# Single-batch attention steps: folding the 128 rows of the weighted sum to 64 and taking the column sum with one matmul behind the out-projection

## The chip, the cores and the metric

One Trainium2 chip, 8 cores on two dies (cores 0 to 3 and 4 to 7). Every core runs the same program on two of the 16 batches and never talks to another core. The metric is the device time of the slowest core, in microseconds (us). Durations are quoted from one profiled execution of the kernel before, on its slowest core (core 3).

## The reference, cut to what matters

A transformer layer with adaptive layer norm: attention, then a mixture of low-rank experts. Only the attention matters here:

```python
scores = jnp.einsum('bhqd,bhkd->bhqk', q, k) / jnp.sqrt(jnp.float32(D_HEAD))
probs = jax.nn.softmax(scores, axis=-1)
values = jnp.einsum('bhqk,bhkd->bhkd', probs, v)
values = values.transpose(0, 2, 1, 3).reshape(b, s, N_HEADS * D_HEAD)
out = jnp.einsum('bsf,fh->bsh', values, w_o)
```

The third line sums the probabilities over the queries alone: each value row k is multiplied by the column sum of the softmax over all 256 queries. So there is no product of probabilities and values; what is wanted of a head is one number for each key, spread to all 128 channels.

## The kernel before, in words

**Tiling.** There are 16 heads of 128 channels and two batches of 256 tokens in each core. Heads 0 to 7 are done for both batches in one step (steps 0 to 7, `FULL` = 8); heads 8 to 15 are done for batch 0 (steps 8 to 15) and then for batch 1 (steps 16 to 23), one batch a step: the single-batch steps, 16 of them (`TAIL` = 8 for each batch, `STEPS`, line 50). Behind step 23 comes a tail in which the feed-forward tiles start, and then 14 feed-forward tiles that run mostly on TensorE (PE). All products are made of two-part operands: a high part (fp32r, "hi") and the rest ("lo"). A product of two split operands is three matmuls (`three_pass`, lines 137 to 141).

**One single-batch step i, by engine.** Each engine has its own list of instructions, written out by hand, and takes them in that order; semaphores carry the rest.

- PE (loop at line 765): `scores(i)` (6 matmuls; waits until the exponentials of step i-1 are done, line 540), `project(i+2)` (12), `column_sums(i-1)` (2 matmuls with a matrix of ones, lines 559 and 560: high part, then low part), `project_values(i-1)` (6), `project_out(i-2)` (6, waits for both parts of the values of step i-2).
- ScalarE (ACT, loop at line 993): `split_pair_hi(i+1)` (line 907, queries and keys of the next step), `split_values_hi(i-2)` (line 892), two `exponentials(i)` (line 901), `copy_column_sums(i-1)` out of PSUM (line 912), `split_wsum_hi(i)` (line 918, waits for the weighted sum of this step), and then the high part of a piece of weights (`split_hi`, line 878): two pieces in steps 8 and 9, one each in steps 11 to 14, 16 and 17, none in the others.
- VectorE (DVE, loop at line 1364): `weigh_values(i-2)` (line 1173: values times column sums; waits for `copy_column_sums(i-2)`), `maximum(i)` (line 1151), `split_pair_lo(i+1)` (line 1144), `split_values_lo(i-2)` (line 1177, up to step 18; GpSimd does it from step 19), and at the end `weigh_rows(i)`: a reciprocal (1159), the first 128 queries times it (`half_sum`, 1162), and the second 128 queries times theirs plus that (`wsum`, 1166). So `wsum` holds the sum of query q and query q+128, on 128 partitions, and PE has only to sum over partitions.
- GpSimd (POOL, loop at line 1544): `split_wsum_lo(i)` (line 1491: wsum less its high part), then the low part of the weight pieces (line 1482), and from step 19 `split_values_lo(i-2)` ahead of these.

From step 18 on the steps also carry the beginning of batch 0's feed-forward part: `residual(0)` (line 1188, step 18), `statistics2(0)` (line 1194, step 19) and `normalise2(0)`, `modulate2(0)`, the router and `routing` (steps 20 to 23), and in step 23 a load of ScalarE's function table (line 1023).

**Behind step 23** ACT copies the masks (line 940), splits the values of step 22, copies the last column sums and splits the masked low-rank inputs; PE turns the masks, does `up_base(0, 0)`, `column_sums(23)`, the last value and out-projections and the first `up_lora`.

What sets the order around the change is these written-out lists alone: no planner, and no DMA of the change's own.

Of the kernel before, what the change touches and what calls it, by code (L numbers as in the profile page):

```python
# [6 lines left out]
F32 = mybir.dt.float32  # L7
# [7 lines left out]
P = 128  # L15
# [163 lines left out]
def layer_kernel(nc, x_tok, x_chan, c_chan, mod_first, mod_rest, heads, ffn, router_w, out):  # L179
    with ExitStack() as ctx:  # L180
# [36 lines left out]
        probs = work.sb("probs", [P, NB, QT, S])  # L217
        half, wsum = work.sb("half_sum", [P, NB, S]), work.sb("wsum", [P, NB, S])
        wsum_hi, wsum_lo = work.sb("wsum_hi", [P, TOK], F32R), work.sb("wsum_lo", [P, TOK], F32R)
        colsum, values = work.sb("colsum", [P, TOK]), work.sb("values", [P, TOK])  # L220
        values_hi, values_lo = work.sb("values_hi", [P, TOK], F32R), work.sb("values_lo", [P, TOK], F32R)
        work.again()
# [100 lines left out]
        scores_ready, negmax_ready, probs_ready = sem("scores_ready"), sem("negmax_ready"), sem("probs_ready")  # L323
        rinv_ready, half_ready, wsum_ready = sem("rinv_ready"), sem("half_ready"), sem("wsum_ready")
        wsum_hi_ready, wsum_lo_ready = sem("wsum_hi_ready"), sem("wsum_lo_ready")
        c_ready, c_copied = sem("colsum_ready"), sem("colsum_copied")
        v_ready, values_ready = sem("v_ready"), sem("values_ready")
        values_hi_ready, values_lo_ready, o_ready = sem("values_hi_ready"), sem("values_lo_ready"), sem("o_ready")
# [24 lines left out]
        def columns(i):  # L353

            _, b, n = STEPS[i]
            return slice(b * S, (b + n) * S)

        def pair_half(i, j):

# [105 lines left out]
        def _(pe):  # L465
# [87 lines left out]
            def column_sums(i):  # L553

                pe.wait_ge(wsum_hi_ready, i + 1)
                pe.wait_ge(wsum_lo_ready, i + 1)
                at_least(pe, c_copied, i)
                cols = columns(i)
                nc.tensor.matmul(ps_c[:, cols], ones_r[:], wsum_hi[:, cols], start=True, stop=False)
                nc.tensor.matmul(ps_c[:, cols], ones_r[:], wsum_lo[:, cols], start=False, stop=True).then_inc(c_ready, 1)  # L560

# [203 lines left out]
            for i in range(NSTEPS):  # L765
                if i < FULL - 1:
                    for b in range(NB):
                        scores(i, [b])
                        project(i + 1, [b])
                else:  # L770
                    scores(i)
                    for n in PROJECTED[i]:
                        project(n)
                if i == LAST_STEP_OF[0] + 5:
                    turn_normalised(0)
                if i == LAST_STEP_OF[0] + 6:
                    router(0)
                if i == LAST_STEP_OF[0] + 8:
                    lora_a(0, 0)
                    lora_a(0, 1)  # L780
                if i >= 1:
                    column_sums(i - 1)
                if i < 2:
                    modulation(1, w_rest, MOD_TILES[i + 1])
                if i >= 2:
                    project_values(i - 1)
                    project_out(i - 2)
                if i == LAST_STEP_OF[0] + 3:
                    turn_residual(0)
            turn_masks(0)  # L790
# [66 lines left out]
        def _(act):  # L857
# [51 lines left out]
            def copy_column_sums(i):  # L909
                act.wait_ge(c_ready, i + 1)  # L910
                at_least(act, values_ready, i)
                nc.scalar.copy(colsum[:, columns(i)], ps_c[:, columns(i)]).then_inc(c_copied, 1)

            def split_wsum_hi(i):
                act.wait_ge(wsum_ready, BATCHES_BEFORE[i + 1])
                at_least(act, c_ready, i)
                flat = wsum[:].rearrange("p j s -> p (j s)")
                nc.scalar.copy(wsum_hi[:, columns(i)], flat[:, columns(i)]).then_inc(wsum_hi_ready, 1)  # L918
# [73 lines left out]
            split_hi(("vo", 1))  # L992
            for i in range(NSTEPS):
                todo = PIECES_OF_STEP[i]
                for n in SPLIT_EARLY[i]:
                    split_pair_hi(n, batches(n)[0])
                if 0 < i < FULL:
                    for piece in todo[:1]:
                        split_hi(piece)
                if i >= 2:  # L1000
                    split_values_hi(i - 2)
                if i == LAST_STEP_OF[0] + 7:
                    split_h2_hi(0)
                first, *others = batches(i)
                exponentials(i, first)
                for n in SPLIT_LATE[i]:
                    split_pair_hi(n, batches(n)[0])
                if i == 0:
                    split_hi(todo[0])
                for j in others:  # L1010
                    exponentials(i, j)
                for n in SPLIT_LATE[i]:
                    if n < FULL:
                        split_pair_hi(n, 1)
                if i >= 1:
                    copy_column_sums(i - 1)
                if i == LAST_STEP_OF[0] + 5:
                    modulate2(0)
                if i == LAST_STEP_OF[0] + 8:
                    tanh_of_gap(0)  # L1020

                    act.wait_ge(tanh_ready, 1)
                    nc.scalar.activation(table_probe[:], tanh_gap[:], ACT.Silu).then_inc(probe_ready, 1)
                late = todo[1:] if i < FULL else todo
                if i >= FULL:
                    split_wsum_hi(i)
                for piece in late[:2]:
                    split_hi(piece)
                if i < FULL:
                    split_wsum_hi(i)  # L1030
                for piece in late[2:]:
                    split_hi(piece)
            copy_masks(0, [0])
            split_values_hi(NSTEPS - 2)
            copy_masks(0, [1])
# [54 lines left out]
        def _(dve):  # L1090
# [63 lines left out]
            def weigh_rows(i, j):  # L1154

                n = BATCHES_BEFORE[i] + j - STEPS[i][1]
                rows = slice(j * QT, (j + 1) * QT)
                dve.wait_ge(probs_ready, QT * (n + 1))
                nc.vector.reciprocal(rinv[:, rows], rowsum[:, rows]).then_inc(rinv_ready, 1)
                dve.wait_ge(rinv_ready, n + 1)  # L1160
                share = first_probs(i, j) if i < FULL else half[:, j, :]
                nc.vector.tensor_scalar(share, first_probs(i, j), rinv[:, j * QT:j * QT + 1], None, ALU.mult).then_inc(half_ready, 1)

                at_least(dve, wsum_lo_ready, i)
                dve.wait_ge(half_ready, n + 1)
                nc.vector.scalar_tensor_tensor(wsum[:, j, :], probs[:, j, 1, :], rinv[:, j * QT + 1:j * QT + 2], share,  # L1166
                                               ALU.mult, ALU.add).then_inc(wsum_ready, 1)
# [310 lines left out]
        def _(pool):  # L1478
# [5 lines left out]
            def split_h2_lo(q):  # L1484
                pool.wait_ge(h2_hi_ready, q + 1)
                nc.gpsimd.tensor_tensor(h2_lo[q][:], h2_32[:], h2_hi[q][:].bitcast(F32), ALU.subtract).then_inc(h2_lo_ready, 1)

            def split_wsum_lo(i):
                pool.wait_ge(wsum_hi_ready, i + 1)
                flat = wsum[:].rearrange("p j s -> p (j s)")  # L1490
# [53 lines left out]
            for i in range(NSTEPS):  # L1544
# [5 lines left out]
                    split_h2_lo(0)  # L1550
                    spread_first_choice(0)
                if i >= FULL:
                    split_wsum_lo(i)
                left = [] if i >= FULL else PIECES_OF_STEP[i][2 if i == FULL - 2 else 3:]
                for piece in PIECES_OF_STEP[i][:len(PIECES_OF_STEP[i]) - len(left)]:
                    split_lo(piece)
# [96 lines left out]
```

## Time and profile before

| What | us |
|---|---|
| median of the runs of before (3: 250.16 to 250.34) | 250.22 |
| the profiled execution, its own time | 250.32 |
| its span on the slowest core (core 3), first to last instruction | 248.5 |
| spans of all eight cores | 246.9 to 248.5 |
| PE busy | 242.3 |
| DVE, ACT, POOL busy | 173.7, 148.9, 140.5 |

How to read it: the profiled execution takes 250.32 us, of which 248.5 are its span; the 1.8 us around it belong to no instruction. "Busy" of PE counts overlapped matmuls once; each matmul of 256 columns is shown with some 0.28 us, but the next one starts 0.12 us later, so the distance of starts is the price of a matmul in a full stream. Likewise an instruction of ACT, DVE or POOL is shown with its full length, and the next one on the same engine may start before it ends.

### The profile page before, as it was taken

What the parts mean: (1) busy time and instruction counts of PE and PEld (TensorE: products, weight loads), DVE (VectorE), ACT (ScalarE), POOL (GpSimd) and SP (SyncE); (2) the same over time, 40 slices, a digit from 0 to 9 for tenths busy, and PEclk for the clock granted to TensorE, in tenths of its full rate; (3) what the DMA queues carried; (4) which work ended last, traced back from release to release, by engine and by line L of the source; (5) the groups of instructions that cost most, each with busy time, mean ns of one, the idle gap of its engine ahead of it and who ended that gap; (6) DMA issues with size and microseconds to landing.
All of it is one profiled execution on the core that took longest, in us unless ns stands there. A gap on an engine that the chain in (4) does not pass through costs nothing.

```text
span 248.5 us, 5349 instructions; the slowest of 8 cores (246.9 to 248.5 us)
## 1 busy us (share of the span) xinstructions
PE 242.3 (98%) x1934; PEld 236.2 (95%) x1934; DVE 173.7 (70%) x388; ACT 148.9 (60%) x396; POOL 140.5 (57%) x152
## 2 busy tenths in 40 slices
PE   7899999999999999999999999999999999999995
PEld 7789989999989999999999989999999999999994
DVE  1576788786777668878887985889746685333394
ACT  2196888888787676867667686744455333333331
POOL 1435597887867563543444528798957844333320
PEclk9999999888999999999999999999999999999999
DMA  6899534345044000210200000222200001000001
GB/s 126 255 301 301 204 96 140 110 158 179 0 171 170 3 1 0 87 66 22 84 3 0 1 3 0 85 88 87 84 3 0 0 3 44 3 0 4 1 0 42
DMA packets 5786, 18.17 MB, mean 73 GB/s; under 512 B 896, under 2 KB 1408, under 8 KB 5632
## 3 DMA queue, kind: packets, MB, share of 16 engines
q1 hardware_dynamic: 5616, 17.84, 22.4%
q8 instruction: 15, 0.25, 0.4%
q14 instruction: 11, 0.09, 0.1%
q10 hardware_dynamic: 144, 0.00, 0.0%
HBM read 17.31 MB, written 0.52 MB: 72 GB/s over the span
## 4 chain that ended last, share of the span: by engine, by line
PE 90%; DVE 4%; DMA 2%; issue 1%; ACT 1%; POOL 0%; SPq 0%; DVEq 0%
PE ps_s L139 6%; PE ps_s L141 6%; PE ps_s L140 6%; PE ps_o L139 6%; PE ps_o L141 5%; PE ps_o L140 5%; PE ps_k L139 5%; PE ps_q L139 5%; PE ps_q L141 5%; PE ps_q L140 5%; PE ps_k L141 5%; PE ps_k L140 5%; PE ps_v L139 4%; PE ps_v L140 4%; PE ps_v L141 4%; DMA x_sb<-x_tok 2%
## 5 line engine op out<-in xcount | busy, mean ns | idle before, releaser
L1491 POOL TENSOR_TENSOR wsum_lo<-wsum,wsum_hi 128x256 fp32r<-128x256 f32 (+1 forms) x24 | 22.2, 924 | 36.3 <-ACT wsum_hi L918 36.3
L1151 DVE TENSOR_REDUCE negmax<-ps_s 128x2 f32<-128x512 f32 x32 | 21.9, 688 | 15.1 <-PE ps_s L141 14.9
L1482 POOL TENSOR_TENSOR qk_lo<-raw_chunk,qk_hi 128x512 fp32r<-128x512 f32 x16 | 20.6, 1289 | 12.0 <-ACT qk_hi L878 12.0
L918 ACT CAST wsum_hi<-wsum 128x256 fp32r<-128x256 f32 (+1 forms) x24 | 11.5, 477 | 23.1 <-DVE wsum L1166 23.0
L1521 POOL TENSOR_TENSOR first_weighted<-glu,weightT 128x256 f32<-128x256 f32 x14 | 10.8, 771 | 25.4 <-DVE glu L1280 25.4
L901 ACT ACTIVATE probs<-ps_s,negmax 128x256 f32<-128x256 f32 x48 | 22.5, 474 | 2.7 <-DVE negmax L1151 2.6
L1482 POOL TENSOR_TENSOR vo_lo<-raw_chunk,vo_hi 128x512 fp32r<-128x512 f32 x16 | 20.6, 1288 | 2.8 <-ACT vo_hi L878 2.8
L1482 POOL TENSOR_TENSOR late_lo<-raw_chunk,late_hi 128x512 fp32r<-128x512 f32 x14 | 19.3, 1389 | 1.1 <-DVE chosen_by_rank L1245 1.1
L139 PE MATMUL ps_s<-pair_hi 128*128 128x256 f32 x64 | 18.8, 293 | 0.0
L141 PE MATMUL ps_s<-pair_hi,pair_lo 128*128 128x256 f32 x64 | 18.3, 285 | 0.0
L140 PE MATMUL ps_s<-pair_lo,pair_hi 128*128 128x256 f32 x64 | 18.2, 285 | 0.0
L139 PE MATMUL ps_o<-values_hi,vo_hi 128*128 128x256 f32 x64 | 18.1, 283 | 0.0
L141 PE MATMUL ps_o<-values_hi,vo_lo 128*128 128x256 f32 x64 | 17.9, 280 | 0.0
L140 PE MATMUL ps_o<-values_lo,vo_hi 128*128 128x256 f32 x64 | 17.9, 280 | 0.0
L141 PE MATMUL ps_k<-h_hi,qk_lo 128*128 128x256 f32 x60 | 17.0, 284 | 0.0
L141 PE MATMUL ps_q<-h_hi,qk_lo 128*128 128x256 f32 x60 | 17.0, 284 | 0.0
L140 PE MATMUL ps_k<-h_lo,qk_hi 128*128 128x256 f32 x60 | 17.0, 283 | 0.0
L140 PE MATMUL ps_q<-h_lo,qk_hi 128*128 128x256 f32 x60 | 17.0, 283 | 0.0
L139 PE MATMUL ps_q<-h_hi,qk_hi 128*128 128x256 f32 x60 | 17.0, 283 | 0.0
L139 PE MATMUL ps_k<-h_hi,qk_hi 128*128 128x256 f32 x60 | 17.0, 283 | 0.0
L967 ACT CAST v_hi<-second_weighted 128x256 fp32r<-128x256 f32 x14 | 5.7, 406 | 18.7 <-POOL second_weighted L1521 18.3
L139 PE MATMUL ps_o<-v_hi,late_hi 128*128 128x256 f32 x54 | 15.6, 289 | 0.0
(323 smaller groups left out, 1016.6 us busy)
## 6 DMA issues: line engine op xcount, KB each, us to landing
raw_chunk<-heads SPq DMA_DIRECT2D x15, 512.0 KB, 5.7
raw_chunk<-ffn SPq DMA_DIRECT2D x12, 512.0 KB, 3.4
mod_rest_sb<-mod_rest SPq DMA_DIRECT2D x1, 1024.0 KB, 9.1
x_sb<-x_tok SPq DMA_DIRECT2D x2, 256.0 KB, 5.2
mod_first_sb<-mod_first SPq DMA_DIRECT2D x1, 512.0 KB, 7.1
raw_chunk<-heads SPq DMA_DIRECT2D x2, 256.0 KB, 6.1
x2T<-x_chan SPq DMA_DIRECT2D x1, 512.0 KB, 10.9
yT<-y_out SPq DMA_DIRECT2D x4, 128.0 KB, 1.8
```

Source lines behind the costliest of these rows:

```text
L139: nc.tensor.matmul(out, w_hi, x_hi, start=first, stop=False, **kw)
L140: nc.tensor.matmul(out, w_hi, x_lo, start=False, stop=False, **kw)
L141: return nc.tensor.matmul(out, w_lo, x_hi, start=False, stop=last, **kw)
L901: nc.scalar.activation(target, score_bank(i, j)[:, t * S:(t + 1) * S], ACT.Exp, bias=negmax[:, n:n + 1], accum_out=rowsum[:, n:n + 1]).the ...
L918: nc.scalar.copy(wsum_hi[:, columns(i)], flat[:, columns(i)]).then_inc(wsum_hi_ready, 1)
L967: nc.scalar.copy(v_places_of(b, f, k)[0][:], src[:]).then_inc(v_hi_ready[k], 1)
L1151: nc.vector.tensor_reduce(negmax[:, j * QT:(j + 1) * QT], score_bank(i, j)[:].rearrange("p (q s) -> p q s", q=QT), AX.X, ALU.max, negate=T ...
L1482: nc.gpsimd.tensor_tensor(lo, source, hi.bitcast(F32), ALU.subtract).then_inc(w_lo_ready, 1)
L1491: nc.gpsimd.tensor_tensor(wsum_lo[:, columns(i)], flat[:, columns(i)], wsum_hi[:, columns(i)].bitcast(F32), ALU.subtract).then_inc(wsum_lo ...
L1521: nc.gpsimd.tensor_tensor(target[:], glu[k][:], weightT[b][:, k, :], ALU.mult).then_inc(weighted[k], 1)
```

## The change

In the single-batch steps the 128 partitions of `wsum` are folded to 64 ahead of the matmul: ACT copies partitions 64 to 127 down to partitions 0 to 63 (`lower_upper_half`), POOL adds the two halves (`fold_wsum`), ACT rounds the folded sum to its high part into partitions 0 to 63 of a tile (`split_folded_hi`), POOL writes the low part into partitions 64 to 127 of the same tile (`split_folded_lo`). One matmul with ones then sums all 128 partitions, high and low parts together. The matmul is moved from ahead of `project_values` to behind `project_out`; the copy of the column sums out of PSUM moves from behind the exponentials of its step to the head of the next step's list on ACT. Steps 0 to 7 stay as they are.

```diff
+        halves = [wsum_hi[:, r * S:(r + 1) * S] for r in range(2)]
...
+        def upper(i):
+            return half[0:P // 2, 1 - STEPS[i][1], :]
+        def folded(i):
+            return wsum[0:P // 2, 1 - STEPS[i][1], :]
...
             def column_sums(i):
                 at_least(pe, c_copied, i)
                 cols = columns(i)
+                if i >= FULL:
+                    nc.tensor.matmul(ps_c[:, cols], ones_r[:], halves[i % 2], start=True, stop=True).then_inc(c_ready, 1)
+                    return
                 nc.tensor.matmul(ps_c[:, cols], ones_r[:], wsum_hi[:, cols], start=True, stop=False)
...
-                if i >= 1:
+                if 1 <= i <= FULL:
                     column_sums(i - 1)
...
                 if i >= 2:
                     project_values(i - 1)
                     project_out(i - 2)
+                if i > FULL:
+                    column_sums(i - 1)
...
+            def lower_upper_half(i):
+                act.wait_ge(wsum_ready, BATCHES_BEFORE[i + 1])
+                act.wait_ge(c_ready, FULL)
+                at_least(act, folded_ready, i - FULL)
+                nc.scalar.copy(upper(i), wsum[P // 2:P, STEPS[i][1], :]).then_inc(upper_ready, 1)
+            def split_folded_hi(i):
+                act.wait_ge(folded_ready, i - FULL + 1)
+                act.wait_ge(c_ready, max(i - 1, FULL))
+                nc.scalar.copy(halves[i % 2][0:P // 2, :], folded(i)).then_inc(wsum_hi_ready, 1)
...
             for i in range(NSTEPS):
                 todo = PIECES_OF_STEP[i]
+                if i > FULL + 1:
+                    copy_column_sums(i - 2)
                 for n in SPLIT_EARLY[i]:
                     split_pair_hi(n, batches(n)[0])
+                if i > FULL:
+                    split_folded_hi(i - 1)
...
-                if i >= 1:
+                if 1 <= i <= FULL:
                     copy_column_sums(i - 1)
...
                 if i >= FULL:
-                    split_wsum_hi(i)
+                    lower_upper_half(i)
...
+            split_folded_hi(NSTEPS - 1)
+            copy_column_sums(NSTEPS - 2)
             copy_masks(0, [0])
             split_values_hi(NSTEPS - 2)
...
+                if i == LAST_STEP_OF[0] + 1:
+                    dve.wait_ge(folded_ready, TAIL)
                 share = first_probs(i, j) if i < FULL else half[:, j, :]
...
+            def fold_wsum(i):
+                pool.wait_ge(upper_ready, i - FULL + 1)
+                at_least(pool, wsum_lo_ready, i)
+                nc.gpsimd.tensor_tensor(folded(i), upper(i), wsum[0:P // 2, STEPS[i][1], :], ALU.add).then_inc(folded_ready, 1)
+            def split_folded_lo(i):
+                pool.wait_ge(wsum_hi_ready, i + 1)
+                nc.gpsimd.tensor_tensor(halves[i % 2][P // 2:P, :], folded(i), halves[i % 2][0:P // 2, :].bitcast(F32), ALU.subtract).then_inc(wsum_lo_ready, 1)
+                pool.wait_ge(wsum_lo_ready, i + 1)
...
                 if i >= FULL:
-                    split_wsum_lo(i)
+                    fold_wsum(i)
+                    split_folded_lo(i)
```

## Rows read from the trace of the kernel before

**Rows 1.** The page, part 1: busy time of PE and its weight loads.

```profile
PE 242.3 (98%) x1934; PEld 236.2 (95%) x1934; DVE 173.7 (70%) x388; ACT 148.9 (60%) x396; POOL 140.5 (57%) x152
```

**Rows 2.** Timeline of PE, steps 14 and 15: start us, length us, engine, instruction.

```profile
103.16 0.28 PE L139 MATMUL ps_s<-pair_hi 128*128 128x256 f32 x1
...
105.28 0.28 PE L559 MATMUL ps_c<-wsum_hi,ones_r 128*128 128x256 f32 x1
105.41 0.28 PE L560 MATMUL ps_c<-wsum_lo,ones_r 128*128 128x256 f32 x1
...
106.91 0.28 PE L139 MATMUL ps_s<-pair_hi 128*128 128x256 f32 x1
```

**Rows 3.** Timeline of ACT, end of step 13 to end of step 14.

```profile
103.41 0.41 ACT L918 CAST wsum_hi<-wsum 128x256 fp32r<-128x256 f32 x1 [0.95 <-DVE wsum L1166]
103.72 0.61 ACT L878 CAST early_hi<-raw_chunk 128x512 fp32r<-128x512 f32 x1
104.24 0.59 ACT L907 ACTIVATE pair_hi<-ps_k 128x512 fp32r<-128x512 f32 x1
104.73 0.37 ACT L892 CAST values_hi<-ps_v 128x256 fp32r<-128x256 f32 x1
104.98 0.49 ACT L901 ACTIVATE probs<-ps_s,negmax 128x256 f32<-128x256 f32 x1
...
105.89 0.39 ACT L912 COPY colsum<-ps_c 128x256 f32<-128x256 f32 x1
107.23 0.41 ACT L918 CAST wsum_hi<-wsum 128x256 fp32r<-128x256 f32 x1 [0.95 <-DVE wsum L1166]
```

**Rows 4.** Timeline of DVE: the end of step 14, and the head of step 20.

```profile
106.05 0.17 DVE L1159 RECIPROCAL rinv<-rowsum 128x2 f32<-128x2 f32 x1 [0.16 <-ACT probs L901]
106.25 0.35 DVE L1162 TENSOR_SCALAR half_sum<-probs,rinv 128x256 f32<-128x256 f32 x1
106.71 0.48 DVE L1166 SCALAR_TENSOR_TENSOR wsum<-probs,rinv,half_sum 128x256 f32<-128x256 f32 x1
...
127.68 0.41 DVE L1173 TENSOR_TENSOR values<-ps_v,colsum 128x256 f32<-128x256 f32 x1
128.01 0.68 DVE L1151 TENSOR_REDUCE negmax<-ps_s 128x2 f32<-128x512 f32 x1
```

**Rows 5.** Timeline of POOL, step 13.

```profile
103.89 0.74 POOL L1491 TENSOR_TENSOR wsum_lo<-wsum,wsum_hi 128x256 fp32r<-128x256 f32 x1 [1.82 <-ACT wsum_hi L918]
104.59 1.30 POOL L1482 TENSOR_TENSOR early_lo<-raw_chunk,early_hi 128x512 fp32r<-128x512 f32 x1
```

**Rows 6.** Timeline of POOL and of DVE, step 22, at the same moment.

```profile
138.56 0.61 POOL L1502 CAST chosen_by_rank<-onehot 128x512 bf16<-128x512 f32 x1 [0.72 <-DVE onehot L1237]
...
138.60 0.71 DVE L1162 TENSOR_SCALAR half_sum<-probs,rinv 128x256 f32<-128x256 f32 x1
```

**Rows 7.** Timeline of ACT: ends of steps 8, 9 and 23, and what follows.

```profile
82.27 0.41 ACT L918 CAST wsum_hi<-wsum 128x256 fp32r<-128x256 f32 x1 [0.60 <-DVE wsum L1166]
...
87.57 0.41 ACT L918 CAST wsum_hi<-wsum 128x256 fp32r<-128x256 f32 x1 [0.95 <-DVE wsum L1166]
...
142.59 1.28 ACT L1023 ACT_TABLE_LOAD   x1
...
143.99 0.39 ACT L918 CAST wsum_hi<-wsum 128x256 fp32r<-128x256 f32 x1
144.29 0.58 ACT L940 COPY masks<-ps_s 128x512 bf16<-128x512 bf16 x1
```

**Rows 8.** Timeline of DVE: work of batch 0's second half, steps 18 and 19.

```profile
121.08 0.86 DVE L1188 SCALAR_TENSOR_TENSOR x2T<-ps_o,modT,x2T 128x256 f32<-128x256 f32 x2
...
123.24 0.75 DVE L1194 BATCH_NORM_STATS2 ln_stats<-ps_s 128x6 f32<-128x256 f32 x2
...
124.32 0.69 DVE L1151 TENSOR_REDUCE negmax<-ps_s 128x2 f32<-128x512 f32 x1
```

**Rows 9.** Timeline of PE: the first low-rank matmul of the feed-forward part.

```profile
147.62 0.39 PE L139 MATMUL ps_k<-a_hi,early_hi 128*128 128x256 f32 x1 [0.19 <-DVE a_lo L1268]
```

More of the change, by code:

```diff
@@ L325, in layer_kernel @@
         wsum_hi_ready, wsum_lo_ready = sem("wsum_hi_ready"), sem("wsum_lo_ready")
+        upper_ready, folded_ready = sem("wsum_upper_ready"), sem("wsum_folded_ready")
         c_ready, c_copied = sem("colsum_ready"), sem("colsum_copied")
```

## The prediction, made before the changed kernel was run

> **What bounds the kernel now.** I read the page first: PE is busy 98% of the span and its weight loads 95% [rows 1], so a matmul less looks like time won. Then PE's timeline in the single-batch steps: starts lie 0.12 us apart, the two column-sum matmuls among them, and a step of 32 matmuls takes 3.75 us (106.91 less 103.16) without a gap [rows 2]. Then I asked what the other engines need for a step, because PE can't run ahead of them: `scores(i+1)` waits for the exponentials of step i. ACT's timeline answers it [rows 3]. From one split of the weighted sum to the next are 3.82 us (107.23 less 103.41): split 0.31 to the next start, weight piece 0.52, queries and keys 0.49, values 0.25, then 2.25 from the first exponential (104.98) to the next split. These 2.25 are a chain: two exponentials, DVE's reciprocal 1.07 behind the first one's start (106.05), the half 0.20 later, `wsum` 0.46 later and 0.48 long [rows 4], then the split 0.04 after that. So exponentials, row weights and split form a **loop through ACT and DVE**, ACT takes its list strictly in order, and in a step with a weight piece the loop (3.82) is already a little longer than PE's step (3.75). Only time in hand from the steps before keeps PE full. Without a piece the loop has 3.30 of work, and PE sets the pace. ACT's idle 0.95 ahead of the split [rows 3] is not spare for everything: it lies inside the chain, and today the copy of the column sums sits there.
>
> **PE's side of the change.** Of 32 matmuls in a step one goes: 16 steps x 0.12 = 1.9 us, if PE stays the bound. Folding to 64 rows saves nothing by itself; the saving is the second matmul.
>
> **ACT's, DVE's and POOL's side.** Let U be the start of the copy of the upper half in step i-1, which takes the place of the split at 103.41; nearest row, same form, 0.31 to the next start and 0.41 long [rows 3]. From U the next step now reads:
> - the piece, if there is one (+0.52);
> - `copy_column_sums(i-2)`, no longer behind the exponentials but ahead of everything. It takes 0.39 [rows 3] until its result is there; ACT goes on sooner, after about 0.25, the distance of the values split out of PSUM at 104.73, which has the same shape;
> - queries and keys, 0.49;
> - `split_folded_hi(i-1)`, new: 0.31 by the row of the split. It waits for POOL's fold: 0.41 for the copy, 0.07 to POOL's start (103.89 behind 103.41 + 0.41), 0.74 for an add of this shape [rows 3, 5], 0.04 back: not before U + 1.26;
> - values 0.25, then the exponentials.
>
> DVE meanwhile has `weigh_values(i-2)` at the head of its list. It waits for that copy, and `maximum(i)` is queued behind it, 0.33 later (128.01 less 127.68), 0.68 long [rows 4]; the exponentials wait for the maximum.
>
> With one piece: 0.31 + 0.52 + 0.39 = 1.22, + 0.04 + 0.33 + 0.04 + 0.68 = 2.31 to the first exponential by DVE (2.13 by ACT's own list), + 2.25 = **4.55 a step**. Without a piece: by DVE 1.79, by the fold 1.26 + 0.31 + 0.25 = 1.82, so about 1.85 + 2.25 = **4.10**. With two pieces 5.07. PE has only 31 x 0.12 = 3.6 us for a step, so its 1.9 us are not won: PE waits for the exponentials and for the values in every step from 10 on.
>
> **A further cost on POOL.** It now does two adds a step, the second only when `split_folded_hi` is done (U + 2.0), so a weight piece runs from about U + 2.8 to 4.1 (0.74 and 1.30 [rows 5]). DVE's half, due at 2.31 + 1.07 + 0.20 = U + 3.57, falls into it. Bounds: nothing, or as in the one row where it starts with a POOL instruction running, 0.71 instead of 0.35 [rows 4, 6], +0.36; I take +0.36, the only row of this pair. The Trainium skill (Advanced Engine Details and Errata, VectorE Performance Modes, Mode Summary) says that GpSimd and two-port vector instructions block each other; by this row the trace agrees, and without that rule the sum below would be 2.2 us less.
>
> **The sum over the steps,** from U of step 8 to U of step 23, before 143.99 - 82.27 = 61.72 [rows 7]:
> - step 9: 5.30 as before (87.57 less 82.27 [rows 7]); it still has the long values and out-projection of step 7, and no copy moved;
> - step 10: 5.07; 12 to 15 and 17: 5 x 4.55 = 22.75; POOL's 0.36 in these six: 2.16;
> - steps 11, 16, 20, 21: 4 x 4.10 = 16.4;
> - step 18: 4.55 + 0.70, as the residual's 0.86 [rows 8] stands ahead of the reciprocal, which has little slack left: 5.25;
> - step 19: 4.10 + 1.40: the statistics take 1.08 ahead of the maximum (124.32 less 123.24 [rows 8]), and I add 0.3 for the normalising that waits on POOL's longer list: 5.5;
> - step 22: 5.6 and step 23: 4.9, estimates: the routing and the table load of 1.28 [rows 7] stand in the same chain as before. Lower bound 5.2 and 4.5 (4.10 and the part of that work that can't overlap), upper 6.2 and 5.3 if routing's small operations meet POOL.
>
> Sum 5.30 + 5.07 + 22.75 + 2.16 + 16.4 + 5.25 + 5.5 + 5.6 + 4.9 = 72.9, against 61.72: **+11.2 us**.
>
> **The tail.** ACT's next instruction behind the split of step 23 was the copy of the masks, 0.30 later [rows 7]. Now it has `split_folded_hi(23)` at U + 1.26 (0.31) and `copy_column_sums(22)` (0.25) first: masks at 1.82, 1.5 us later, and with them the masked inputs, their low parts and the low-rank matmul at 147.62 that PE waits for [rows 9]. PE's last column sum moves alike (two adds on POOL in place of one). Behind that point the work is unchanged and PE full, so all of it is passed on: **+1.5**.
>
> Weight pieces get ready some 2 us later on POOL, and SP's loads that wait for their places with them; the code uses a piece several steps after its split: nothing. If that cover failed, a late piece would hold PE for at most the same 2 us.
>
> Total: 250.32 + 11.2 + 1.5 = **263.0 us**. The profiled execution is 0.1 above the median of the runs (250.22), which is inside the measurement's noise; some 0.2% (0.5 us) is about what it can tell from no change.
>
> **Rivals.**
> - **PE stays the bound**: 250.32 - 1.9 = 248.4. For it: 98% busy [rows 1]. The Trainium skill (Perfetto Trace Analysis, Identifying the Most-Contended Engine) has the most-contended engine found and optimised first; by that rule this is the outcome. It decides if the new loop is under 3.6 us a step, which means that the copy, the split of the fold and `weigh_values` all overlap the exponentials' chain. Against it: the old loop adds up to its measured 3.82, and ACT's list gets at least 0.25 + 0.31 longer outside the idle stretch. Chance 5%.
> - **Only the tail moves**: loops absorbed, -1.9 + 1.5: 249.9. It needs the same overlap. 2%.
> - **A shorter loop**: POOL doesn't hold DVE (-2.2), the fold of 64 rows costs half, so that DVE's 1.79 holds in place of 1.85 in four steps (-0.2), ACT's own 2.13 holds instead of 2.31 (-1.2), steps 22 and 23 at their lower bounds (-0.8), tail +0.5 (-1.0): 257.6. 20%.
> - **POOL holds DVE more**: the half also loses 0.4 to 0.7 in steps 9 and 10, where two pieces follow each other, the low part of the values 0.6 each in steps 17 and 18, and 1.0 in steps 22 and 23: about 267. 15%.
>
> **How the numbers follow.** The forecast near 263 has the remaining 58%. Slower in sum: 58 + 20 + 15 = 93%, same 2%, faster 5%. All cases of the slower side lie between 257.6 and 267; I put the range at 257 to 267, which leaves out the two cases of 7% and some of the ends.
>
> **What would show it.** In the changed kernel's trace: the starts of the copy of the upper half about 4.5 to 4.9 us apart in steps 12 to 15 and 4.1 in steps 11, 16, 20 and 21; the first exponential about 2.3 behind that copy, ended by the maximum; idle time of PE of 0.5 to 1.3 us in each single-batch step, ahead of the scores or the out-projection, where before there is none; the half's length 0.7 in steps with a piece; the low-rank matmul of rows 9 near 160. The prediction is wrong if PE's step stays at 3.6 to 3.75, if ACT waits for no copy and no fold, or if PE's granted clock falls where it now idles, which I have not priced.

## The result, and the profile after

The changed kernel takes 266.47 us (median of 4 runs, 265.76 to 266.95) against 250.28 us for the kernel before on the same chip: ratio 1.0647, 95% interval 1.0615 to 1.0678. It is slower by 16.2 us. The forecast was 263.0 with a range of 257 to 267.

The page's head and part 1 of the changed kernel, to hold against [rows 1]:

```profile
span 264.5 us, 5396 instructions; the slowest of 8 cores (262.8 to 264.5 us)
PE 243.5 (92%) x1918; PEld 233.8 (88%) x1918; DVE 178.3 (67%) x388; ACT 155.7 (59%) x412; POOL 152.9 (58%) x168
```

PE has its 16 matmuls less and is no longer full: its share falls from 98% to 92%. What it waits for, the two longest lines of the waits of PE (engine, line, releaser: us in total, times, longest):

```profile
PE ps_o L139 <- DVE values_lo L1211: 8.7, 9, 1.3
PE ps_o L139 <- POOL values_lo L1539: 3.7, 5, 1.2
```

These 12.4 us in 14 waits lie at the out-projection, for values that come late: in step 12 their weighing on DVE waits 1.45 us for ACT's copy of the column sums, as the rows below show. The reason is on ACT. Its timeline in the changed kernel, from the copy of the upper half at the end of step 11 (L933, the U of the prediction) to that of step 12, and then the tail; the old step and the old tail are in [rows 3, 7]:

```profile
98.77 0.41 ACT L933 COPY half_sum<-wsum 64x256 f32<-64x256 f32 x1 [1.21 <-DVE wsum L1200]
99.20 0.62 ACT L893 CAST early_hi<-raw_chunk 128x512 fp32r<-128x512 f32 x1
99.74 0.36 ACT L927 COPY colsum<-ps_c 128x256 f32<-128x256 f32 x1
100.00 0.60 ACT L922 ACTIVATE pair_hi<-ps_k 128x512 fp32r<-128x512 f32 x1
100.49 0.40 ACT L938 CAST wsum_hi<-wsum 64x256 fp32r<-64x256 f32 x1
100.78 0.37 ACT L907 CAST values_hi<-ps_v 128x256 fp32r<-128x256 f32 x1
101.25 0.48 ACT L916 ACTIVATE probs<-ps_s,negmax 128x256 f32<-128x256 f32 x1
...
103.82 0.41 ACT L933 COPY half_sum<-wsum 64x256 f32<-64x256 f32 x1 [1.55 <-DVE wsum L1200]
...
158.21 0.41 ACT L933 COPY half_sum<-wsum 64x256 f32<-64x256 f32 x1 [0.37 <-DVE wsum L1200]
159.45 0.41 ACT L938 CAST wsum_hi<-wsum 64x256 fp32r<-64x256 f32 x1 [0.84 <-POOL wsum L1525]
159.77 0.36 ACT L927 COPY colsum<-ps_c 128x256 f32<-128x256 f32 x1
160.03 0.58 ACT L966 COPY masks<-ps_s 128x512 bf16<-128x512 bf16 x1
```

DVE's timeline: the weighted sum of steps 9 and 10, then step 12:

```profile
86.94 1.33 DVE L1200 SCALAR_TENSOR_TENSOR wsum<-probs,rinv,half_sum 128x256 f32<-128x256 f32 x1
...
93.35 1.33 DVE L1200 SCALAR_TENSOR_TENSOR wsum<-probs,rinv,half_sum 128x256 f32<-128x256 f32 x1
...
100.19 0.43 DVE L1207 TENSOR_TENSOR ps_v<-ps_v,colsum 128x256 f32<-128x256 f32 x1 [1.45 <-ACT colsum L927]
100.53 0.68 DVE L1183 TENSOR_REDUCE negmax<-ps_s 128x2 f32<-128x512 f32 x1
...
102.51 0.69 DVE L1196 TENSOR_SCALAR half_sum<-probs,rinv 128x256 f32<-128x256 f32 x1
103.30 0.48 DVE L1200 SCALAR_TENSOR_TENSOR wsum<-probs,rinv,half_sum 128x256 f32<-128x256 f32 x1
```

And POOL's, the second weight piece of step 9 and then step 12:

```profile
86.65 1.34 POOL L1516 TENSOR_TENSOR vo_lo<-raw_chunk,vo_hi 128x512 fp32r<-128x512 f32 x1
...
99.31 0.73 POOL L1525 TENSOR_TENSOR wsum<-half_sum,wsum 64x256 f32<-64x256 f32 x1 [2.14 <-ACT half_sum L933]
100.96 0.73 POOL L1529 TENSOR_TENSOR wsum_hi<-wsum,wsum_hi 64x256 fp32r<-64x256 f32 x1 [0.92 <-ACT wsum_hi L938]
101.77 1.28 POOL L1516 TENSOR_TENSOR early_lo<-raw_chunk,early_hi 128x512 fp32r<-128x512 f32 x1
```

Read step 12 across the three. ACT's copy of the column sums (99.74) ends at 100.10; the weighing on DVE waits for it (idle 1.45), the maximum starts 0.34 behind and ends at 101.21, and the exponentials start at 101.25. By its own list, the copy of the column sums in it, ACT would have come to them at 101.03, 0.25 behind the values. Then DVE's half, 0.35 long in [rows 4], takes 0.69: POOL's weight piece runs from 101.77 to 103.05, and the half ends 0.15 behind it (103.20). The step is 5.05 us long (103.82 less 98.77), where PE has 31 matmuls, 3.6 us. In the tail the masks start 1.82 behind the copy of the upper half (160.03 less 158.21), where they stood 0.30 behind the split in [rows 7].

The distances from one split (or upper copy) on ACT to the next, worked out in the same way from ACT's rows of every run, in us. A column is the step that ends there; step 13 stands for 12 to 15, which are alike; "sum" runs from step 8 to step 23 as in [rows 7], "tail" from step 23 to the first low-rank matmul of [rows 9]. The lower rows are the experiments.

| kernel | 9 | 10 | 11 | 13 | 16 | 17 | 18 | 19 | 20, 21 | 22 | 23 | sum | tail |
|---|---|---|---|---|---|---|---|---|---|---|---|---|---|
| before | 5.30 | 4.51 | 3.70 | 3.82 | 3.49 | 3.85 | 4.64 | 4.31 | 7.00 | 5.60 | 4.05 | 61.72 | 3.63 |
| predicted | 5.30 | 5.43 | 4.10 | 4.91 | 4.10 | 4.91 | 5.25 | 5.50 | 8.20 | 5.60 | 4.90 | 72.90 | 5.10 |
| changed | 6.16 | 6.41 | 4.05 | 5.03 | 4.10 | 5.28 | 5.28 | 5.58 | 8.26 | 5.92 | 4.87 | 76.06 | 5.11 |
| move alone | 5.28 | 5.10 | 4.06 | 4.58 | 4.06 | 4.57 | 5.11 | 5.33 | 8.11 | 5.59 | 4.54 | 70.05 | 3.87 |
| fold, old places | 6.15 | 6.13 | 4.04 | 4.78 | 4.08 | 4.85 | 4.84 | 5.58 | 8.35 | 6.42 | 4.96 | 74.51 | 4.84 |
| POOL order | 5.43 | 5.64 | 4.05 | 4.70 | 4.13 | 4.71 | 5.49 | 5.62 | 8.24 | 6.41 | 4.85 | 73.37 | 5.11 |
| maximum first | 5.42 | 5.64 | 4.06 | 4.49 | 4.14 | 4.54 | 4.74 | 5.84 | 8.82 | 5.99 | 4.51 | 71.67 | 5.10 |
| middle place | 5.42 | 5.42 | 4.06 | 4.23 | 4.15 | 4.28 | 4.68 | 5.65 | 8.62 | 5.48 | 5.32 | 70.01 | 4.84 |
| tail order | 6.17 | 6.38 | 4.05 | 5.02 | 4.08 | 5.28 | 5.28 | 5.58 | 8.23 | 6.41 | 4.85 | 76.43 | 4.72 |
| one more copy | 5.30 | 4.64 | 3.61 | 4.12 | 3.65 | 4.15 | 4.66 | 4.62 | 7.28 | 5.66 | 4.05 | 64.10 | 3.60 |
| one matmul only | 5.28 | 4.51 | 3.60 | 3.82 | 3.46 | 3.86 | 4.63 | 4.33 | 6.95 | 5.36 | 4.06 | 61.33 | 3.59 |
| piece in gap | 5.24 | 4.50 | 3.72 | 3.75 | 3.75 | 3.84 | 4.64 | 4.32 | 6.98 | 5.61 | 4.06 | 61.68 | 3.59 |
| one matmul, gap | 5.24 | 4.52 | 3.53 | 3.64 | 3.64 | 3.85 | 4.63 | 4.32 | 6.96 | 5.37 | 4.06 | 60.65 | 3.58 |

What to see: the changed kernel's steps lie near the predicted ones, except steps 9, 10 and 17. Its sum is 14.3 longer than before and its tail 1.5, together 15.8 of the 16.2 us.

Differences of 0.5 us in the column of step 22, and in the sums by it, need not be the work of an edit. In the one profiled execution of the changed kernel this step takes 5.92 us on five cores and 6.41 on three. A tie decides, on all eight cores: DVE's `ranked` (line 1265) and POOL's low part of the values (line 1539) start within 0.01 us of each other, on core 7 at 150.40 and on core 3 at 149.24, and `ranked` takes 0.17 on core 7 and 0.75 on core 3, where POOL's work holds it.

### The profile page after: what moved, and what is told of

The parts are those of the page before. It is cut to its first block, busy times and chain, and to the rows that moved or that the text cites. A ratio compares the mean times of both kernels' runs of the same rounds, so it can differ in the third digit from the quotient of the medians.

```text
span 264.5 us, 5396 instructions; the slowest of 8 cores (262.8 to 264.5 us)
## 1 busy us (share of the span) xinstructions
PE 243.5 (92%) x1918; PEld 233.8 (88%) x1918; DVE 178.3 (67%) x388; ACT 155.7 (59%) x412; POOL 152.9 (58%) x168
## 4 chain that ended last, share of the span: by engine, by line
PE 57%; DVE 19%; ACT 9%; issue 6%; DMA 3%; POOL 3%; SPq 0%; DVEq 0%; ACTq 0%; POOLq 0%
DVE wsum L1200 4%; PE ps_s L139 4%; PE ps_o L139 4%; PE ps_s L141 4%; PE ps_s L140 4%; PE ps_o L141 4%; PE ps_o L140 4%; DMA mod_first_sb<-mod_first 3%; PE ps_q L139 3%; PE ps_q L140 3%; PE ps_q L141 3%; ACT probs L916 3%; DVE half_sum L1196 3%; PE ps_k L139 3%; PE ps_v L139 3%
## 5 line engine op out<-in xcount | busy, mean ns | idle before, releaser
L139 PE MATMUL ps_o<-values_hi,vo_hi 128*128 128x256 f32 x64 | 19.0, 297 | 12.4 <-DVE values_lo L1211 8.7
L1525 POOL TENSOR_TENSOR wsum<-half_sum,wsum 64x256 f32<-64x256 f32 x16 | 11.7, 731 | 24.1 <-ACT half_sum L933 24.1
L139 PEld LDWEIGHTS ps_o<-values_hi,vo_hi 128*128 128x128 f32 x64 | 12.0, 187 | 15.2 <-issue 13.3
L933 ACT COPY half_sum<-wsum 64x256 f32<-64x256 f32 x16 | 6.5, 406 | 22.6 <-DVE wsum L1200 22.6
L1529 POOL TENSOR_TENSOR wsum_hi<-wsum,wsum_hi 64x256 fp32r<-64x256 f32 x16 | 11.7, 728 | 13.1 <-ACT wsum_hi L938 13.1
```

Source lines behind the costliest of these rows:

```text
L139: nc.tensor.matmul(out, w_hi, x_hi, start=first, stop=False, **kw)
L933: nc.scalar.copy(upper(i), wsum[P // 2:P, STEPS[i][1], :]).then_inc(upper_ready, 1)
L1525: nc.gpsimd.tensor_tensor(folded(i), upper(i), wsum[0:P // 2, STEPS[i][1], :], ALU.add).then_inc(folded_ready, 1)
L1529: nc.gpsimd.tensor_tensor(halves[i % 2][P // 2:P, :], folded(i), halves[i % 2][0:P // 2, :].bitcast(F32), ALU.subtract).then_inc(wsum_lo_r ...
```

## The experiments

All were timed against the kernel before on the same chip, where it took 249.7 to 250.0 us; experiments are compared with each other by their distance from it.

**The two halves of the change, one at a time.** First the move without the fold: both column-sum matmuls stay, behind the out-projection, and the copy goes to the head of ACT's next step.

```diff
-                if i >= 1:
+                if 1 <= i <= FULL:
                     column_sums(i - 1)
...
                     project_out(i - 2)
+                if i > FULL:
+                    column_sums(i - 1)
...
             for i in range(NSTEPS):
                 todo = PIECES_OF_STEP[i]
+                if i > FULL + 1:
+                    copy_column_sums(i - 2)
...
-                if i >= 1:
+                if 1 <= i <= FULL:
                     copy_column_sums(i - 1)
...
+            copy_column_sums(NSTEPS - 2)
             copy_masks(0, [0])
```

(The high and low parts alternate between two places, as the changed kernel's do.)

> The kernel before, with no fold: two matmuls, high and low split as before (in two places by turns, so that the next split needn't wait for the matmul), but the column sum behind the out-projection and its copy at the head of ACT's next step, as the change has them. Loop theory (copy, then weighing of the values, then the maximum, then the exponentials): 4.55 us between splits in steps with one weight piece, 4.04 without, 5.07 with two; POOL's list is the old one, so it does not hold DVE's half. Sum over steps 9 to 23 about 70.0 us against 61.7 before, tail +0.3: 259 us. Rival, that the fold's own extra instructions make the loss: within 1 us of the kernel before, 250 to 251.

Measured: 258.78 us, ratio 1.0359 (1.0328 to 1.0390), +9.1 us; a step takes 4.58 with a piece and 4.06 without. The move by itself is dear.

Then the fold without the move, from the changed kernel:

```diff
-                if 1 <= i <= FULL:
+                if i >= 1:
                     column_sums(i - 1)
...
-                if i > FULL:
-                    column_sums(i - 1)
...
-                if 1 <= i <= FULL:
+                if i >= 1:
                     copy_column_sums(i - 1)
...
             split_folded_hi(NSTEPS - 1)
-            copy_column_sums(NSTEPS - 2)
             copy_masks(0, [0])
```

(The copy at the head of ACT's step is gone too.)

> The changed kernel with the fold and one matmul, but the column sum ahead of the value projection and its copy behind the exponentials, as before the change. Loop theory: ACT's list still has the split of the folded sum ahead of the exponentials, which waits for POOL's fold: 4.07 us a step without a piece, 4.25 with one by ACT's list, and about 4.8 if POOL's weight piece still holds DVE's half; sum over steps 9 to 23 about 73.6, tail +1.3: 263.5 us. Rival, that the place alone makes the loss: 248.4 to 250.3.

Measured: 263.80 us, ratio 1.0561 (1.0527 to 1.0595), +14.1 us. So the two, +9.1 and +14.1, don't add up to 16.2. Rows of this kernel tell why. ACT's timeline, step 12:

```profile
97.76 0.40 ACT L931 COPY half_sum<-wsum 64x256 f32<-64x256 f32 x1 [0.72 <-DVE wsum L1195]
...
99.77 0.47 ACT L914 ACTIVATE probs<-ps_s,negmax 128x256 f32<-128x256 f32 x1
...
102.54 0.41 ACT L931 COPY half_sum<-wsum 64x256 f32<-64x256 f32 x1 [1.27 <-DVE wsum L1195]
```

DVE's and POOL's of the same step:

```profile
101.02 0.90 DVE L1191 TENSOR_SCALAR half_sum<-probs,rinv 128x256 f32<-128x256 f32 x1
```

```profile
100.48 1.29 POOL L1511 TENSOR_TENSOR early_lo<-raw_chunk,early_hi 128x512 fp32r<-128x512 f32 x1
```

The exponentials start 2.01 behind the upper copy, 0.44 later than behind the split of [rows 3] (104.98 less 103.41 is 1.57): 0.31 for ACT's extra instruction, and 0.12 because ACT goes on 0.43 and not 0.31 behind the upper copy, as in the changed kernel. But now the half begins earlier in POOL's piece and takes 0.90 in place of 0.35. In the changed kernel, where the exponentials start at 2.48, the half meets less of the piece (0.69). In both the half ends 0.15 behind the piece (here 101.92 and 101.77), so a hold costs what is left of the piece when the half starts. One delay covers part of the other. In steps 11 and 16, without a piece, either part of the change alone gives 4.04 to 4.08, and both together give 4.05 and 4.10: the wait for the maximum and the wait for the fold run beside each other.

**POOL's order.** The changed kernel with the first weight piece between the two adds:

```diff
                 if i >= FULL:
                     fold_wsum(i)
+                    for piece in ahead[:1]:
+                        split_lo(piece)
+                        pool.wait_ge(w_lo_ready, POOL_AT[piece] + 1)
+                    ahead = ahead[1:]
                     split_folded_lo(i)
```

(`ahead` is the list of the step's pieces; the loop behind takes what is left of it.)

> The changed kernel with one thing moved on POOL: the first weight piece of a step between the fold and the low part of the folded sum, in the time in which POOL waits anyway. Theory, that POOL's late weight pieces hold DVE's half and weighted sum: half back to 0.36 in steps 12 to 15, 4.7 us a step instead of 5.03; steps 9 and 10 about 5.5 instead of 6.16 and 6.41; in all 3.2 us less than the changed kernel: 263.2 us. Rival, that POOL's pieces only fill waiting time of DVE: 266.5 unchanged.

Measured: 263.02 us, ratio 1.0526 (1.0494 to 1.0558). DVE's timeline in steps 9 and 10:

```profile
87.17 0.48 DVE L1200 SCALAR_TENSOR_TENSOR wsum<-probs,rinv,half_sum 128x256 f32<-128x256 f32 x1
...
92.81 0.48 DVE L1200 SCALAR_TENSOR_TENSOR wsum<-probs,rinv,half_sum 128x256 f32<-128x256 f32 x1
```

With POOL's second piece out of its way the weighted sum takes 0.48 again, where it took 1.33, and steps 9 and 10 shrink by 0.73 and 0.77. The half is still held there by the second piece (0.54 and 0.77 long); in steps 12 to 15 it is back at 0.35. The same work in another order on POOL is worth 2.9 us (16.2 less 13.3), so POOL's hold on DVE is a cost of its own.

**Where the maximum's wait sits.** The kernel of POOL's order with the maximum ahead of the weighing, in steps 10 to 23:

```diff
-                if i >= 2:
+                if 2 <= i <= FULL + 1:
                     weigh_values(i - 2)
...
                 maximum(i, batches(i)[0])
+                if i > FULL + 1:
+                    weigh_values(i - 2)
```

> The changed kernel with POOL's order of the run before it (first piece between fold and low part), and on DVE the maximum ahead of the weighing of the values in steps 10 to 23. If the maximum that is queued behind the weighing ends the wait of the exponentials in steps with a piece, these go from 4.70 to about 4.5 us (ACT's own list), the others stay at 4.05 to 4.1 by the fold: about 1.2 us less than the 263.0 of that run, 261.8. Rival, that ACT's list alone sets the loop: 263.0 unchanged.

Measured: 261.35 us, ratio 1.0467 (1.0447 to 1.0487). ACT's timeline in step 13:

```profile
102.18 0.41 ACT L933 COPY half_sum<-wsum 64x256 f32<-64x256 f32 x1 [1.21 <-DVE wsum L1200]
...
104.44 0.47 ACT L916 ACTIVATE probs<-ps_s,negmax 128x256 f32<-128x256 f32 x1
```

The exponentials start 2.26 behind the upper copy, where they stood at 2.48; a step of 12 to 15 falls from 4.70 to 4.49, and the sum by 1.7. So DVE's weighing ahead of the maximum did hold the exponentials. But the values get later for it in other steps: 20 and 21 take 8.82 against 8.24, and in step 21 ACT's split of the values waits 0.47 for the weighing.

**A place between.** With POOL's new order, the column sum goes between the values and the out-projection, and ACT's copy goes back behind the exponentials:

```diff
                     project_values(i - 1)
-                    project_out(i - 2)
                 if i > FULL:
                     column_sums(i - 1)
+                if i >= 2:
+                    project_out(i - 2)
...
-                if i > FULL + 1:
-                    copy_column_sums(i - 2)
...
-                if 1 <= i <= FULL:
+                if i >= 1:
                     copy_column_sums(i - 1)
...
             split_folded_hi(NSTEPS - 1)
-            copy_column_sums(NSTEPS - 2)
```

> The changed kernel with three things together: the copy of the column sums back behind the exponentials, the one matmul between the value projection and the out-projection (so that the fold is ready for it), and the first weight piece on POOL between fold and low part. Loop theory: what is left in the loop is the fold and its split: 4.07 us a step without a piece, 4.25 to 4.4 with one; steps 9 and 10 5.4 and 5.2; sum over steps 9 to 23 about 70.7, tail +1.2: 259 to 260.5 us. Rival, that the places and POOL's order were all that was wrong with the change: 248 to 250.

Measured: 259.15 us, ratio 1.0379 (1.0355 to 1.0403). ACT's timeline:

```profile
100.18 0.41 ACT L934 COPY half_sum<-wsum 64x256 f32<-64x256 f32 x1
...
102.19 0.47 ACT L917 ACTIVATE probs<-ps_s,negmax 128x256 f32<-128x256 f32 x1
```

Again 2.01 to the exponentials; in this step neither the maximum nor POOL holds anything, and 4.23 is left. So a step of 12 to 15 of the changed kernel (5.03) comes apart by the runs, in this order: 3.82 as before; 0.41 for ACT's one instruction more and the later start behind the upper copy (4.23); 0.26 for the copy of the column sums at the head of ACT's list (4.49, with the maximum first); 0.21 for the maximum queued behind the weighing (4.70, POOL's order); 0.33 for POOL's hold on the half.

**Is ACT's list the bound already in the kernel before?** One more copy of the same size on ACT, into a buffer that is free then (and one wait ahead of the loop, until the ones are written):

```diff
+                if i > FULL:
+                    nc.scalar.copy(half[:, 1 - STEPS[i][1], :].rearrange('p (t s) -> p t s', t=2), ones[:].unsqueeze(1).broadcast_to([P, 2, P]))
```

> The kernel before with one more ACT instruction at the head of steps 9 to 23, a copy of 128x256 ones into a place that nobody reads; PE's work is unchanged. Loop theory: 3.82 + 0.31 = 4.13 us between splits in steps with one piece, more than PE's 3.75, so PE falls behind there by some 0.3 a step once its time in hand is used: 251.5 to 253 us. Rival, that PE sets the pace and ACT has room (60% busy): 250.3.

Measured: 251.83 us, ratio 1.0083 (1.0054 to 1.0113), +2.1 us, and the step with a piece goes from 3.82 to 4.12. ACT's timeline:

```profile
98.72 0.41 ACT L918 CAST wsum_hi<-wsum 128x256 fp32r<-128x256 f32 x1 [0.95 <-DVE wsum L1169]
99.03 0.61 ACT L878 CAST early_hi<-raw_chunk 128x512 fp32r<-128x512 f32 x1
99.55 0.40 ACT L997 COPY half_sum<-ones 128x256 f32<-128x256 f32 x1
...
102.84 0.41 ACT L918 CAST wsum_hi<-wsum 128x256 fp32r<-128x256 f32 x1 [0.95 <-DVE wsum L1169]
```

The idle time ahead of the split is 0.95 here as in [rows 3], though the list is 0.31 longer: an instruction at the head of the list doesn't fill it, it pushes the whole chain back.

**What one matmul less is worth.** The kernel before without the matmul of the low part:

```diff
+                if i >= FULL:
+                    nc.tensor.matmul(ps_c[:, cols], ones_r[:], wsum_hi[:, cols], start=True, stop=True).then_inc(c_ready, 1)
+                    return
```

> The kernel before without the low part's matmul in the single-batch steps (the column sums there leave out the low part of the weighted sum); every split, copy and place is unchanged. It prices the saving alone. PE's step falls from 3.75 to 3.63 us. If PE were the bound everywhere: 16 x 0.12 = 1.9 us less than the kernel before. Loop theory: the loop of 3.82 in steps 12 to 15 and 17 is unchanged and now 0.19 longer than PE's step, so PE's time in hand is used up there and PE waits some 0.3 to 0.8 in all: 1.0 to 1.6 us less.

Measured: 249.33 us (11 runs), ratio 0.9971 (0.9954 to 0.9988), 0.5 to 0.7 us won. Both expectations missed: 16 matmuls of 0.12 us on an engine 98% busy gave back about a third of their 1.9 us, less than the loop theory left of it. Steps 12 to 15 stay at 3.82, the loop's length. The steps from 18 on save 0.3 in sum, nearly all of it in step 22; what holds the others there was not tried.

**A shorter loop alone, then with one matmul less.** In the kernel before the weight piece goes into ACT's idle time ahead of the split:

```diff
                 late = todo[1:] if i < FULL else todo
+                if i > FULL + 1:
+                    for piece in late:
+                        split_hi(piece)
+                    late = []
                 if i >= FULL:
                     split_wsum_hi(i)
```

> The kernel before with one thing moved on ACT: in steps 11 to 17 the weight piece is split ahead of the weighted sum's split, in the 0.95 us in which ACT waits for it, instead of behind it. The loop through ACT and DVE falls from 3.82 to 3.30 us in these steps, and PE's 32 matmuls are left as the bound: splits 3.75 apart. PE was full there before, so the time should not change: within 0.4 us of the kernel before. If PE is already held by the loop there, up to 0.5 us less.

Measured: 249.96 us (12 runs), ratio 0.9993 (0.9978 to 1.0008); steps 12 to 15 are now at 3.75, which is PE's 32 matmuls. So the idle time can be used by an instruction put directly ahead of the split. Step 16 is 3.75 as well, where it was 3.49: steps 12 to 16 take 18.77 in sum, 18.76 before. The kernel before made good in step 16 what the loop had lost, so a shorter loop alone wins nothing. Then the same with the matmul of the low part left out:

> The same move, and the low part's matmul left out in the single-batch steps (the column sums there leave out the low part of the weighted sum), as in the run that prices the saving alone. If the loop of 3.82 is what kept that saving at about 0.7 us, steps 12 to 15 and 17 now go from 3.82 to PE's 3.63 and the saving grows by 5 x 0.19 = 0.95 to about 1.6 us: ratio to the kernel before about 0.9935. If the saving was lost elsewhere (the later steps, the tail), it stays at 0.5 to 0.9 us: ratio 0.997.

Measured: 248.68 us (7 runs), ratio 0.9943 (0.9922 to 0.9964), 1.3 to 1.4 us won. ACT's timeline:

```profile
101.15 0.64 ACT L881 CAST early_hi<-raw_chunk 128x512 fp32r<-128x512 f32 x1
102.21 0.41 ACT L921 CAST wsum_hi<-wsum 128x256 fp32r<-128x256 f32 x1 [0.42 <-DVE wsum L1173]
...
104.78 0.64 ACT L881 CAST early_hi<-raw_chunk 128x512 fp32r<-128x512 f32 x1
105.84 0.41 ACT L921 CAST wsum_hi<-wsum 128x256 fp32r<-128x256 f32 x1 [0.42 <-DVE wsum L1173]
```

The step is 3.63 (105.84 less 102.21), PE's 31 matmuls. Neither edit alone shortens a step of 12 to 15 below 3.75; the two together do. Loop and PE bound these steps side by side. The intervals of the two ratios overlap a little, so that the saving doubles rests on the rows: the sum is 61.33 without and 60.65 with the piece in the gap.

**The tail.** The changed kernel with the last split of the fold behind the column sums and the first masks:

```diff
-            split_folded_hi(NSTEPS - 1)
             copy_column_sums(NSTEPS - 2)
             copy_masks(0, [0])
+            split_folded_hi(NSTEPS - 1)
```

> The changed kernel with one thing moved behind step 23: ACT copies the column sums of step 22 and the first half of the masks ahead of the split of the last folded sum. If the masks behind that split were what makes the tail 1.5 us longer, the first low-rank matmul follows the last copy of an upper half by about 3.7 us instead of 5.1. If the last column sum, with two adds on POOL in place of one, holds it too, by 4.6 to 4.8, and the run is 0.3 to 0.5 us shorter than the changed kernel.

Measured: 265.71 us, ratio 1.0643 (1.0620 to 1.0666), which the interval doesn't tell from the changed kernel's. The tail is 4.72 in place of 5.11. The masks start 0.57 behind the upper copy now (158.47 less 157.90) in place of 1.82, but only 0.4 of that 1.25 comes back, and in the profiled execution step 22 is the long one (6.41), which hides it in the sum. PE's timeline names what else is late, the last column sum:

```profile
160.44 0.36 PE L570 MATMUL ps_c<-wsum_hi,ones_r 128*128 128x256 f32 x1 [1.01 <-ACT wsum_hi L938]
```

PE waits 1.01 for it. The row names ACT's split, which ended at 159.54; POOL's low part of the folded sum ended at 160.34, 0.10 ahead of the matmul, and is what came last. That this is what holds the rest of the tail is argued from this wait; no run took the wait away.

No kernel here that does the whole computation beat the kernel before beyond its interval.

## Why the prediction was right, and where its sizes were off

The mechanism is the one forecast: PE stops being the bound, and the loop through ACT and DVE gets longer than PE's step. The sizes, by the prediction's steps:

- **Steps without a piece**, 4.10 forecast: 4.05 in step 11, 4.10 in step 16, 4.09 and 4.17 in steps 20 and 21. Held.
- **Steps with one piece**, 4.55 and 0.36 for POOL's hold, 4.91: 5.03 in steps 12 to 15, above the 4.5 to 4.9 named as the sign. The wait of the exponentials is ended by the maximum, as forecast, but at 2.48, not 2.31. The 0.12 lie behind the upper copy: ACT's next start is 0.43 later (99.20 less 98.77), not the 0.31 that I took from the split's row. The hold measured 0.34, and that it is so near the 0.36 is luck: it is not a fixed price but the rest of POOL's instruction. The half of [rows 6] ends at 139.31, also 0.14 behind POOL's; with the fold in the old places the hold is 0.55, in step 17 0.58.
- **Step 9**, "5.30 as before": 6.16. This is the step that failed. I argued that no copy moved there and left it unpriced, though the fold puts one more add on POOL ahead of its two pieces already in that step, and a wait of 1.2 us for ACT's split between the two adds. The second piece (86.65 to 87.99) meets `wsum`, which takes 1.33 in place of 0.48: 0.85 of the 0.86.
- **Step 10**, 5.07 and 0.36: 6.41. The half is held as priced; `wsum` is held too, 0.85 again, and 0.12 come from the upper copy. I had priced a hold for the half alone, and never for the weighted sum, an instruction of the same engine 0.46 behind it. POOL's other order gives 5.43 and 5.64, which shows the cause.
- **Step 17**: 5.28 against 4.91, as the half takes 0.93; POOL's piece there is 1.50 long and not 1.28 (rows in the last section). **Step 22**: 5.92, inside its bounds of 5.2 to 6.2, but 6.41 on three cores of the same execution: that it fits is luck. **Steps 18, 19 and 23**: within 0.1.
- **The sum** is therefore 76.06 against 72.9, 3.2 us too short, of which steps 9 and 10 are 1.84, steps 12 to 15 0.5, steps 17 and 22 0.7. **The tail**: 1.48 against 1.5. The total missed by 3.5 us of 16.2. That the time lies inside the range, 0.5 us below its end, is in part luck: the end was taken from the rival "POOL holds DVE more", whose terms were other ones than those that came.
- **PE's waits** lie at the out-projection, one of the two places named. Its granted clock did not fall: 0.996 in the mean on the slowest core, 0.989 before. Only cores 0 and 1, which were not the slowest, fell, to 0.979 from 0.998 and 0.999.

The rivals. "PE stays the bound" fell twice: one more copy on ACT, with PE untouched, cost 2.1 us, and one matmul less a step gave 0.5 to 0.7 of 1.9. The rule that the prediction named for it (the Trainium skill, Perfetto Trace Analysis, Identifying the Most-Contended Engine) picks PE here, whose weight loads are busy 95% [rows 1]; the measurement decides, and by it the loop through ACT and DVE has to be shortened as well, as the 1.3 to 1.4 us of the two edits together show. "Only the tail moves" fell with it. "A shorter loop" fell: POOL does hold DVE, and the add on 64 partitions takes 0.73 against 0.74 on 128 [rows 5]. "POOL holds DVE more" named steps 9 and 10 and a time of 267, close to the result, but by the half and by the low part of the values; the runs show `wsum` instead, and step 18 stayed at 5.28 against 5.25. So its direction was right and its instruction wrong.

That weight pieces come later cost nothing that PE's waits show.

## What to carry to other kernels

Before an operation is taken off the busiest engine, add up the chain that feeds it; here, in steps with a weight piece, that chain was as long as PE's step, and 0.31 us more on ACT cost more than 0.12 us less on PE could give. Where a step gets one instruction more on POOL, go through every instruction of DVE that its work then runs beside, not only the first one, and price a hold by the part of POOL's instruction that is left when DVE's starts. Splitting and folding on 64 partitions saves nothing on the engines that do it if their instruction takes as long as on 128.

## What the runs showed of the hardware that I had not expected

- POOL's piece holds the `scalar_tensor_tensor` with two inputs in SBUF (the on-chip memory of the tiles that are not named `ps_`; those lie in PSUM, where the matmuls write) as it holds the half: 0.48 becomes 1.33 while it runs, and back to 0.48 once it is out of the way. The Trainium skill (GPSIMD Engine Reference, 1. Specifications) names vector instructions with two SBUF inputs beside the two-port modes as those that GpSimd contends with; these rows agree.
- The hold lasts until POOL's instruction is done, however long that is. In the kernels traced here a held half ends 0.14 to 0.16 us behind POOL's instruction, whether the half takes 0.52 or 1.07, and a held weighted sum 0.27 to 0.28 behind it.
- It seems to go the other way too. In step 17 of the changed kernel DVE's low part of the values, with both inputs in SBUF, starts just ahead of POOL's piece, and the piece takes 1.50:

```profile
125.97 0.41 DVE L1211 TENSOR_TENSOR values_lo<-values,values_hi 128x256 fp32r<-128x256 f32 x1
126.75 0.93 DVE L1196 TENSOR_SCALAR half_sum<-probs,rinv 128x256 f32<-128x256 f32 x1
```

```profile
126.03 1.50 POOL L1516 TENSOR_TENSOR late_lo<-raw_chunk,late_hi 128x512 fp32r<-128x512 f32 x1
```

  In step 12 the same instruction of DVE has one input in PSUM, and POOL's piece of the same size beside it takes 1.28. No run changed this alone.
- An add or subtraction on POOL takes 0.73 on 64 partitions and 0.74 on 128; a copy on ACT 0.41 on either.
- Behind the copy of partitions 64 to 127 to partitions 0 to 63 ACT's next instruction starts 0.43 later when it is the weight piece; in steps 11 and 16, where the copy of the column sums follows, and behind the split it is 0.31. What makes the 0.12 was not tried.
